# Second feed-forward product taken by token from the second block on, with the LayerNorm factors loaded as rows

**Trace summary.** One profiled execution on the slowest core, in us unless ns is written; L12 is line 12 of the kernel. 1 busy time (PEld: TensorE's weight loads), 2 busy tenths in 40 slices (PEclk: granted clock), 3 DMA queues, 4 the chain that ended last, 5 costly groups with the idle time before them and its releaser, 6 DMA issues.

```text
span 397.7 us, 4686 instructions
## 1 busy us (share of the span) xinstructions
PE 332.3 (84%) x1560; PEld 260.7 (66%) x1563; DVE 275.9 (69%) x596; ACT 261.2 (66%) x376; POOL 75.1 (19%) x85
## 2 busy tenths in 40 slices
PE   0002697369899988999999999999999999999994
PEld 0001234234678866888888888888888888888883
DVE  4999988978646844856758586675948668493423
ACT  4896788868996771674847568385666847556540
POOL 1656896683711000000000000000000000000000
PEclk9999999659999996999999999999999999999999
DMA  7800102000100033011110201111030110000101
GB/s 231 329 0 1 54 1 89 18 1 0 54 0 2 0 105 107 0 58 50 53 53 19 89 2 53 53 54 53 0 103 5 53 54 0 2 0 0 56 0 53
DMA packets 7486, 18.44 MB, mean 46 GB/s; under 512 B 803, under 2 KB 4131, under 8 KB 7206
## 3 DMA queue, kind: packets, MB, share of 16 engines
q1 hardware_dynamic: 7168, 17.96, 13.1%
q10 hardware_dynamic: 294, 0.19, 0.2%
HBM read 17.10 MB, written 1.05 MB: 46 GB/s over the span
## 4 chain that ended last, share of the span: by engine, by line
PE 68%; ACT 11%; DVE 11%; issue 5%; DMA 3%; POOL 1%; ACTq 0%; DVEq 0%; POOLq 0%
PE psum L1100 29%; PE psum L1082 29%; PE psum L1128 3%; PE psum L1111 2%; DMA condb<-cond_dram 1%; ACT gs L499 1%; PE psum L1038 1%; PE psum L1059 1%; DVE sums L696 1%; DMA stage<-w_dram 1%; DVE eu L716 1%; PE psum L1039 1%; ACT qh L477 1%; ACT h_hi L507 1%; ACT eu L451 1%
## 5 line engine op out<-in xcount | busy, mean ns | idle before, releaser
L499 ACT ACTIVATE gs<-psum,cols 128x512 f32<-128x512 f32 x96 | 66.3, 690 | 93.6 <-PE psum L1082 93.3
L1082 PE MATMUL psum<-xt_hi,w1s 128*128 128x512 f32 x384 | 121.7, 398 | 1.4 <-ACT gs L499 1.4
L1100 PE MATMUL psum<-h_hi,w2s 128*128 128x512 f32 x384 | 119.8, 393 | 3.1 <-DVE h_lo L805 3.1
L805 DVE TENSOR_TENSOR h_lo<-gs,h_hi 128x512 fp32r<-128x512 f32 x96 | 67.9, 708 | 47.9 <-ACT h_hi L507 46.8
L1100 PEld LDWEIGHTS psum<-h_hi,w2s 128*128 128x128 f32 x384 | 72.1, 189 | 18.7 <-DVE h_lo L805 4.0
L1082 PEld LDWEIGHTS psum<-xt_hi,w1s 128*128 128x128 f32 x384 | 71.0, 190 | 15.5 <-ACT gs L499 1.7
L1082 PE MATMUL psum<-xt_lo,w1s 128*128 128x512 f32 x192 | 75.4, 393 | 0.0
L1100 PE MATMUL psum<-h_lo,w2s 128*128 128x512 f32 x192 | 75.3, 392 | 0.0
L507 ACT CAST h_hi<-gs 128x512 fp32r<-128x512 f32 x96 | 59.7, 623 | 2.8
L1082 PEld LDWEIGHTS psum<-xt_lo,w1s 128*128 128x128 f32 x192 | 36.3, 189 | 7.9 <-DVE xt_lo L797 0.2
L1100 PEld LDWEIGHTS psum<-h_lo,w2s 128*128 128x128 f32 x192 | 36.3, 189 | 7.7
(11 more groups left out here) (121 smaller groups left out, 428.8 us busy)
## 6 DMA issues: line engine op xcount, KB each, us to landing
stage<-w_dram SPq DMA_DIRECT2D x24, 512.0 KB, 3.5
w0raw<-w_dram SPq DMA_DIRECT2D x2, 1024.0 KB, 11.8
kt<-k_ch_dram SPq DMA_DIRECT2D x4, 256.0 KB, 6.0
x_tok<-x_tok_dram SPq DMA_DIRECT2D x1, 1024.0 KB, 8.8
out_dram<-xn SPq DMA_DIRECT2D x8, 128.0 KB, 1.8
condb<-cond_dram ACTq DMA_DIRECT2D x1, 128.0 KB, 5.9
b02b<-b_dram SPq DMA_DIRECT2D x1, 128.0 KB, 9.5
cols<-cols_dram ACTq DMA_DIRECT2D x1, 44.0 KB, 2.9
```

The source lines that it names most:

```text
L499: nc.scalar.activation(gs[:, n % RING], psum[:, n % 2], ACT.Gelu, bias=col(COL_B1, (u // 2) * HK + m)).then_inc(g_ready, 1)
L805: nc.vector.tensor_tensor(h_lo[:, n % RING], gs[:, n % RING], h_hi[:, n % RING].bitcast(F32), ALU.subtract).then_inc(hlo_ready, 1)
L1082: mm = nc.tensor.matmul(psum[:, n % 2], w1s[i % 2][:, c, part, m * P:(m + 1) * P], x[g][:, c], start=(c == 0 and part == 0 and x is xt_hi) ...
L1100: mm = nc.tensor.matmul(psum[:, y_bank(g) + c], w2s[i % 2][:, k, part, c * P:(c + 1) * P], h[:, n % RING], start=(k == 0 and part == 0 and ...
```

**Timings so far.**

| what | value |
|---|---|
| median of three runs | 399.83 us (397.39 to 400.02) |
| the profiled execution, its own time | 399.47 us |
| its span | 397.7 us |
| TensorE matmul busy | 332.3 us (84%) |
| TensorE weight load busy | 260.7 us (66%) |
| VectorE busy | 275.9 us (69%) |
| ScalarE busy | 261.2 us (66%) |
| GpSimd busy | 75.1 us (19%) |
| chain that ended last, by engine | PE 68%, ACT 11%, DVE 11% |
| granted TensorE clock, mean over the span | 0.969 of full speed |

**Reference program.**

```python
def _block(x, w1, b1, w2, b2):          # x [tokens, 256], w1 [1024, 256], w2 [256, 1024]
    h = gelu(einsum('bsd,hd->bsh', x, w1) + b1, approximate=False)
    return einsum('bsh,dh->bsd', h, w2) + b2 + x

def _layernorm(x, g, b):
    mu = mean(x, axis=-1); var = mean(square(x - mu), axis=-1)
    return (x - mu) * rsqrt(var + 1e-5) * g + b

x1 = x + quantised_ffn(recurrence0(x, fside, cond))
z = recurrence1(x1, fside, cond)
for i in range(6):
    z = _block(z, W1[i], B1[i], W2[i], B2[i])
    if i < 5:
        z = _layernorm(z, LN_G[i], LN_B[i])
return x1 + z
```

**Change tried.** From the second block on (unit 2), the second product is computed token by channel (`mm2_tok`): the hidden tiles become the stationary operand, 128 tokens at a time, and the weights the moving one. The high hidden part meets high and low weights in one matmul of 512 columns, the low part the high weights in one of 256, so a step has eight matmuls and eight weight loads. The four token tiles have one PSUM bank each, the same four in every unit. VectorE adds the two halves of a bank and the block input in two adds for each tile (`y_first`, `y_second`), into SBUF rows from which the statistics are taken; `to_tokens` and `y_add` remain for units 0 and 1 only. The block input in rows is made by GpSimd (`input_rows`) with LayerNorm factors that a DMA spreads over the partitions for each block. `to_channels` moves from after step 4 to after step 5, and the last unit's last two steps are woven by tile.

```diff
+TOK_FIRST = 2
+XT_STEP = 5
...
+        r = Region(pre_at, 16 * KB)
+        lnt = r.put("lnt", [P, NBLK - 1, 3, C], F32)
+
+        yk = yt[:].rearrange("p c n -> p (c n)").rearrange("p (t c) -> p t c", c=C)
...
+        def xr(v):
+            return th[:, (v % 2) * GTT:(v % 2 + 1) * GTT]
...
         def xt_bank(v, c):
-            return (2, 0)[c] if v == 0 else y_bank(v % 2) + c
+            if v == 0:
+                return (2, 0)[c]
+            return y_bank(v % 2) + c if v <= TOK_FIRST else 6 + c
+
+        def y_tok(t):
+            return psum[:, 2 + t, 0:C], psum[:, 2 + t, C:2 * C]
...
+                if i == 1:
+                    sp.wait_ge(q2t_ps, NT)
+                if i >= 1:
+                    sp.dma_start(lnt[:, i - 1].rearrange("p j c -> p (j c)"), lnb[i - 1].partition_broadcast(P)).then_inc(ln_in, 16)
...
+            def shift(d):
+                pool.wait_ge(ln_in, 16 * d)
+                nc.gpsimd.tensor_tensor(lnt[:, d - 1, 1], lnt[:, d - 1, 1], lnt[:, d - 1, 2], ALU.add).then_inc(shift_ready, 1)
+
+            def input_rows(v):
+                d = v // 2
+                n = GTT * (v - TOK_FIRST)
+                last = d == NBLK - 1
+                for t in range(GTT):
+                    pool.wait_ge(xn_ready, n + t + 1)
+                    nc.gpsimd.tensor_tensor(xr(v)[:, t], xn[v % 2][:, t], lnt[:, d - 1, 0], ALU.mult).then_inc(xr_step, 1)
+                for t in range(GTT):
+                    pool.wait_ge(xr_step, n + t + 1)
+                    if v % 2 == 0 and t == 0:
+                        pool.wait_ge(shift_ready, d)
+                    ins = nc.gpsimd.tensor_tensor(xr(v)[:, t], xr(v)[:, t], lnt[:, d - 1, 1], ALU.add)
+                    ins.then_inc(xr_ready, 1)
+                if last:
+                    m = (v - 2 * (NBLK - 1)) * GTT
+                    for t in range(GTT):
+                        pool.wait_ge(xr_ready, n + t + 1)
+                        nc.gpsimd.tensor_tensor(xr(v)[:, t], xr(v)[:, t], xt1[:, m + t], ALU.add).then_inc(xr_out, 1)
+
+            for v in range(TOK_FIRST, UNITS):
+                if v % 2 == 0:
+                    shift(v // 2)
+                input_rows(v)
...
-                    if m == 4 and u + 1 < UNITS:
+                    if m == XT_STEP and u + 1 < UNITS:
                         x_full(u + 1, 0)
-                    if m == 5 and u + 1 < UNITS:
+                    if m == XT_STEP + 1 and u + 1 < UNITS:
                         x_full(u + 1, 1)
...
+            def y_first(u, t):
+                n = GTT * (u - TOK_FIRST) + t
+                if t == GTT - 1:
+                    dve.wait_ge(y_step, (u + 1) * HK)
+                else:
+                    dve.wait_ge(yk_ps, (GTT - 1) * (u - TOK_FIRST) + t + 1)
+                dve.wait_ge(xr_out if u >= UNITS - 2 else xr_ready, (n if u < UNITS - 2 else n - GTT * (UNITS - 2 - TOK_FIRST)) + 1)
+                nc.vector.tensor_tensor(yk[:, t], y_tok(t)[1], xr(u)[:, t], ALU.add).then_inc(yk_half, 1)
+
+            def y_second(u, t):
+                n = GTT * (u - TOK_FIRST) + t
+                dve.wait_ge(yk_half, n + 1)
+                ins = nc.vector.tensor_tensor(xn[u % 2][:, t] if u >= UNITS - 2 else yk[:, t], y_tok(t)[0], yk[:, t], ALU.add)
+                ins.then_inc(out_ready if u >= UNITS - 2 else yk_ready, 1)
+
+            def yk_stats(u, t):
+                dve.wait_ge(yk_ready, GTT * (u - TOK_FIRST) + t + 1)
+                n = u * LN_STEPS + 2 * t
+                nc.vector.bn_stats(stats[:, t], yk[:, t]).then_inc(ln_step, 1)
+                dve.wait_ge(ln_step, n + 1)
+                nc.vector.bn_aggr(mv[:, t], stats[:, t]).then_inc(ln_step, 1)
...
             def x_hat(u):
                 g = u % 2
+                rows = tok if u < TOK_FIRST else yk
                 for t in range(GTT):
-                    nc.vector.tensor_scalar(xn[g][:, t], tok[:, t], mv[:, t, 0:1], rstd[:, t:t + 1],
+                    nc.vector.tensor_scalar(xn[g][:, t], rows[:, t], mv[:, t, 0:1], rstd[:, t:t + 1],
                                             ALU.subtract, ALU.mult).then_inc(xn_ready, 1)
-
-            def out_add(u, t):
-                g = u % 2
-                dve.wait_ge(tok_ps, 2 * u + t // 2 + 1)
-                nc.vector.tensor_tensor(xn[g][:, t], tok[:, t], xt1[:, g * GTT + t], ALU.add).then_inc(out_ready, 1)
...
             for u in range(1, UNITS):
                 i, g = divmod(u, 2)
                 more = i + 1 < NBLK
-                y_add(u - 1, 0)
-                y_add(u - 1, 1)
-                if u + 1 < UNITS:
+                if u - 1 < TOK_FIRST:
+                    y_add(u - 1, 0)
+                    y_add(u - 1, 1)
                     h_low(u, 0)
                     for t in range(GTT):
                         if t == 2:
                             h_low(u, 1)
                         y_stats(u - 1, t)
+                elif u + 1 < UNITS:
+                    for t in range(GTT):
+                        y_first(u - 1, t)
+                    for t in range(GTT):
+                        y_second(u - 1, t)
+                    h_low(u, 0)
+                    for t in range(GTT):
+                        if t == 2:
+                            h_low(u, 1)
+                        yk_stats(u - 1, t)
+                else:
+                    for t in range(GTT):
+                        y_first(u - 1, t)
+                    for t in range(GTT):
+                        y_second(u - 1, t)
+                    h_low(u, 0)
+                    for m in range(1, HK):
+                        h_low(u, m)
+                if u + 1 < UNITS:
                     newton(u - 1)
                     h_low(u, 2)
                     x_hat(u - 1)
                         else:
                             w_low(i + 1, 2 * g)
                     h_low(u, 4)
+                    h_low(u, 5)
                     x_low(u + 1, 0)
-                    h_low(u, 5)
+                    h_low(u, 6)
                     x_low(u + 1, 1)
-                    h_low(u, 6)
                     if more:
                         if u == 1:
                             w_low(1, 2)
                         else:
                             w_low(i + 1, 2 * g + 1)
                     h_low(u, 7)
-                else:
-                    h_low(u, 0)
-                    h_low(u, 1)
-                    for t in range(GTT):
-                        out_add(u - 1, t)
-                    for m in range(2, HK):
-                        h_low(u, m)
-            y_add(UNITS - 1, 0)
-            y_add(UNITS - 1, 1)
             for t in range(GTT):
-                out_add(UNITS - 1, t)
+                y_first(UNITS - 1, t)
+                y_second(UNITS - 1, t)
...
+            def mm2_tok(u, k, tiles=range(GTT)):
+                i = u // 2
+                n = u * HK + k
+                if k == 0:
+                    pe.wait_ge(wlo_ready, 4 * i)
+                pe.wait_ge(hlo_ready, n + 1)
+                for t in tiles:
+                    ts = slice(t * P, (t + 1) * P)
+                    if k == 0 and u > TOK_FIRST:
+                        if u - 1 >= UNITS - 2:
+                            pe.wait_ge(out_ready, t + 1)
+                        else:
+                            pe.wait_ge(yk_ready, GTT * (u - 1 - TOK_FIRST) + t + 1)
+                    for h in (h_hi, h_lo) if k == 0 else (h_lo, h_hi):
+                        if h is h_hi:
+                            mm = nc.tensor.matmul(psum[:, 2 + t], h[:, n % RING, ts], w2s[i % 2][:, k].rearrange("p a c -> p (a c)"),
+                                                  start=(k == 0), stop=(k == HK - 1))
+                        else:
+                            mm = nc.tensor.matmul(y_tok(t)[0], h[:, n % RING, ts], w2s[i % 2][:, k, 0], start=False, stop=False)
+                    if t == GTT - 1:
+                        mm.then_inc(y_step, 1)
+                    elif k == HK - 1:
+                        mm.then_inc(yk_ps, 1)
...
             for u in range(1, UNITS):
+                step2 = mm2 if u < TOK_FIRST else mm2_tok
                 mm1(u, 0)
                 mm1(u, 1)
-                to_tokens(u - 1)
+                if u - 1 < TOK_FIRST:
+                    to_tokens(u - 1)
                 for m in range(2, HK):
                     mm1(u, m)
-                    mm2(u, m - 2)
-                    if m == 4 and u + 1 < UNITS:
+                    step2(u, m - 2)
+                    if m == XT_STEP and u + 1 < UNITS:
                         to_channels(u + 1)
-                mm2(u, HK - 2)
-                mm2(u, HK - 1)
-            to_tokens(UNITS - 1)
+                if u + 1 < UNITS:
+                    step2(u, HK - 2)
+                    step2(u, HK - 1)
+                else:
+                    step2(u, HK - 2, (0, 1))
+                    step2(u, HK - 1, (0,))
+                    step2(u, HK - 2, (2,))
+                    step2(u, HK - 1, (1,))
```

(12 more changed lines are left out.)

**Forecast.** The prediction took TensorE to bound the kernel in the units. Its terms, -7.8 - 2 + 2.6 + 1, gave about -6 us and a forecast of 393.5 us, range 389.5 to 400.5 us.

**Effect.** New time over old: 1.0107, so slower.

| | median us | runs | ratio to before (95% interval) |
|---|---|---|---|
| before | 399.92 | 4 | |
| after | 402.97 | 4 | 1.0107 (1.0068 to 1.0147) |

The change made the kernel slower by about 1%. The profiled execution took 402.61 us, its span 400.8 us against 397.7 us before. This is the page after: the span, busy times with instruction counts, and the engines of the chain that ended last.

The account below looks back on a forecast made before the run.

Parts of the forecast that it names:

- Nine turns to token rows leave the stream, 7.8 us: Units 2 to 11: nine runs of to_tokens inside TensorE's stream, 0.87 us each, go away, 7.8 us less.
- The end gets about 2 us shorter: After the last matmul: y_add, turns and output adds give way to two adds of tile 3, about 2 us less.
- Eight weight loads a step cost 2.6 us: Second product on TensorE: eight loads for six make a step 1.39 us against 1.36, 2.6 us more over 80 steps.
- VectorE's late low halves lose slack, 1 us in all: Late in a unit, VectorE's low halves lose slack to its added work; 1 us more allowed in all.
- The rival in which the loads stay uncovered, at 416 us: Second product: short matmuls leave 0.08 us of each load uncovered, 26 us over 320 pairs; slower overall got 0.11.

**Why the prediction was wrong.**

The prediction was 393.5 us, faster; the kernel took 402.97 us against 399.92, slower by 1.07% (0.68% to 1.47%). The main cause is contention between VectorE and GpSimd: while GpSimd makes the new block-input rows, 8.6 us of every unit of 23.6, a low half of the hidden tile on VectorE takes 1.22 us in place of 0.69, and TensorE waits for it. With GpSimd's new instructions on 8 of 256 columns, everything else kept, the kernel took 395.33 us: 7.6 us less than the changed kernel, and a ratio of 0.9911 (0.9881 to 0.994) to the one before.

Point by point:

- **Nine turns to token rows leave the stream, 7.8 us.** Right: with GpSimd's new instructions on 8 columns the trace lists no wait of TensorE from unit 2 on, and these turns were no longer in the stream.
- **The end gets about 2 us shorter.** Right, a little low: unit 11 and the end took 26.3 us in place of 29.0. Unit 11 loses a stretch of turns too, 0.87 us, and pays about 0.45 us for its longer steps, so some 2.3 us are the end's own.
- **Eight weight loads a step cost 2.6 us.** The mechanism was right, the size low. Short and long matmuls follow each other at 0.117 and 0.234 us, 351 ns a tile where 348 was put down, but the unit without contention took 23.13 us where 23.55 less 0.87 is 22.68: 0.45 us a unit, 4.5 us if all ten pay it. About 0.35 us of it lies in the eight new steps (1.405 us each for 1.36); the other 0.1 us lies in the steps of the first product behind them, which were not in the sum and take 1.38 us where they took 1.36. The rival in which the loads stay uncovered, at 416 us, fell: the short matmul of 0.117 us covers a load.
- **VectorE's late low halves lose slack, 1 us in all.** This is the step that failed. The sum counted VectorE's eight adds at their price and had no term for GpSimd's 93 new instructions: what they do to the pace of VectorE was put at nothing, without a reason. It cost 7.6 us. In unit 4 VectorE was busy 20.47 us with the rows, 16.94 us with the rows cut to 8 columns, 16.15 us before: the eight adds, less `y_add`, cost 0.8 us, the contention 3.5 us. It took back about 0.47 us in each of units 4 to 8 (23.60 to 23.63 against 23.13 us), 1.0 us in unit 3, 1.8 us in unit 9, where GpSimd also makes a block's shift and adds the residual of the end (14.5 us of work), and 0.5 us in unit 10: 5.7 us in units 3 to 10, and some 2 us in unit 1.
- **Unit 1 was not in the sum at all.** It became 3.5 us longer, more than units 3 to 10 together (2.3 us). TensorE waits there for VectorE's low half of step 7, which comes behind the next block's weights. ScalarE's last copy of these weights waits for their load; it began 18.5 us after the unit's start before and 19.4 us after. The low half ended 7.2 us after that copy began before, and 10.4 us after the change. The change also moved the turn to channels from after step 4 to after step 5. With the old place in this unit and GpSimd's full rows it was 9.2 us, with the new place and hardly any GpSimd work 8.6 us, with neither 7.2 us again. So contention cost some 2 us here, the later turn to channels some 1.3 us and the later weights 0.9 us; 0.6 us came back because, of the time between that low half and the end of the unit, less was spent at half the granted clock.

With both taken out, GpSimd's rows cut to 8 columns and unit 1 in its old order, the kernel took 394.7 us, near the forecast of 393.5. That it came so near is in part luck: the longer steps cost 1.9 us more than was put down, and the 1 us for slack was not needed.

The contention fits what the Trainium skill says on the page "SBUF — State Buffer", section "SBUF: two separate sides": VectorE and GpSimd share one pair of SBUF ports, and an operation of VectorE with two SBUF inputs or in a two-port mode, and one of GpSimd that reads SBUF, each hold it for a whole instruction. The trace agrees: VectorE's operations with two SBUF inputs slowed (0.69 to 1.22 us, 1.22 to 1.75 us), and its adds with one operand in PSUM, with GpSimd beside them, did not (1.49 us for four against 1.47). With the rows on 8 columns, one GpSimd instruction lasted 2.64 us in place of 0.20 while three such operations of VectorE ran without a gap. Whether the normalised rows, which slowed as well, run in a two-port mode no run here shows.

Placement is part of the cause, and that was tested on a kernel that computes everything: with GpSimd's rows held back until the unit before has made its last low half, so that they fall beside adds that read PSUM, the kernel took 398.85 us, 4.1 us less than the changed one and a ratio of 0.9987 (0.9954 to 1.002) to the one before.

What stays open: why the next block's weights come 0.9 us later in unit 1. The load of the factors alone does not show as the cause: the kernel with the rows held back loads them too, and there ScalarE's last copy began 18.7 us after the unit's start, against 18.5 before and 19.4 after. Leaving out that load was not tried.

**What to carry to other kernels.**

Work that is handed to an idle engine is not free because nothing waits for it: ask which operations of the engines that are waited for run beside it, and whether both read SBUF. Put such work beside operations that read PSUM or in stretches where the other engine rests; here that alone was worth 4.1 us. Shorter units left VectorE slack enough here as long as it kept its pace (no wait from unit 2 on with GpSimd's rows on 8 columns), and too little once a low half took 1.22 us. So cost the engines that feed the bounding one at their slowed pace, and look at the odd units (first, last, with extra loads) one by one.

**What the runs showed of the hardware.**

- VectorE's low half of 128x512 takes 0.69 us alone and up to 1.23 us with GpSimd's 128x256 operations beside it; a weights' low half of 128x1024 goes from 1.22 to 1.75 us. GpSimd is slowed too: its eight row operations take 6.1 us beside VectorE's adds from PSUM and 8.6 us beside the low halves.
- Four normalised rows of 128x256 read from SBUF take 1.38 us with GpSimd at rest and 2.23 us with it at work, though only one of their inputs is a tensor in SBUF; the other two are columns of one element.
- fp32r matmuls of 256 and 512 columns, alternating, with a 128x128 weight load each, start 117 and 234 ns apart at the full granted clock.
- The exclusion goes both ways: a GpSimd multiply of 128x8, 0.20 us by itself, took 2.64 us while VectorE ran three operations with two SBUF inputs back to back.
- The granted clock fell to half (1.2 for 2.4 GHz) during a wait of TensorE of 1.9 to 3.3 us in unit 1 or up to 1.5 us after it, in every profile, and stayed there for 3.4 or 6.8 us in all.
